# First maxima of a two-pass attention written into the stack by TensorE, its opening in another order, value products in halves

**Trace summary.** The page is one execution under the profiler, slowest core; times in us unless marked ns, Lnnn a source line. Parts: engine busy times, 40 slices in busy tenths (PEclk is TensorE's granted clock), DMA queues, the critical chain, the costliest instruction groups (busy, mean ns, idle before and its releaser), DMA issues.

```text
span 201.8 us, 3357 instructions
## 1 busy us (share of the span) xinstructions
PE 175.3 (87%) x1065; PEld 86.5 (43%) x1065; DVE 146.5 (73%) x273; ACT 131.2 (65%) x295; POOL 63.1 (31%) x165
## 2 busy tenths in 40 slices
PE   0589979696799699999999999899989999999940
PEld 0257656232434243433334333353446665744520
DVE  2767465996474998989998989549947733399994
ACT  2011475955576688777888787867763466768891
POOL 8996100089931110201111111105400223011662
PEclk9999999999999999999999999999999999999995
DMA  5999514994899000000000000000000000000002
GB/s 146 356 383 338 159 65 124 305 233 126 270 250 208 10 2 2 5 2 3 1 4 1 2 2 2 5 3 0 0 3 2 0 0 3 0 0 0 0 5 107
DMA packets 7388, 15.76 MB, mean 78 GB/s; under 512 B 1226, under 2 KB 3274, under 8 KB 7114
## 3 DMA queue, kind: packets, MB, share of 16 engines
q1 hardware_dynamic: 6282, 11.21, 17.7%
q0 software_dynamic: 1088, 4.33, 8.4%
HBM read 10.68 MB, written 4.72 MB: 76 GB/s over the span
## 4 chain that ended last, share of the span: by engine, by line
PE 59%; issue 12%; DVE 11%; DMA 7%; ACT 5%; POOL 2%; SPq 1%; DVEq 0%; POOLq 0%; ACTq 0%
PE bank L738 11%; PE bank L717 11%; PE bank L934 7%; PE bank L816 6%; PE bank L708 5%; DMA hyper<-in_L_cond_Wdd 4%; DMA Qst<-spare 3%; PE bank L532 3%; PE bank L908 3%; PE bank L724 2%; PE bank L673 2%; PE bank L787 2%; PE bank L634 1%; POOL Vst L410 1%; ACT spare L1056 1%
## 5 line engine op out<-in xcount | busy, mean ns | idle before, releaser
L1415 DVE TENSOR_REDUCE maxes<-bank 128x2 f32<-128x1024 f32 x64 | 75.6, 1220 | 15.1 <-PE bank L708 15.1
L1197 ACT ACTIVATE probs<-bank 128x512 f32<-128x512 f32 x128 | 68.7, 599 | 21.2 <-PE bank L717 20.3
L717 PE MATMUL bank<-Qst,Kst 64*128 64x512 f32 x128 | 45.9, 467 | 3.8 <-DMA Qst<-spare 3.2
L708 PE MATMUL bank<-Kst,Qst 64*128 64x512 f32 x128 | 37.0, 435 | 3.4 <-DVE maxes L1415 3.2
L717 PEld LDWEIGHTS bank<-Qst,Kst 64*128 64x128 f32 x128 | 19.7, 183 | 40.8 <-ACT probs L1197 31.4
L738 PE MATMUL bank<-probs,Vst 128*32 128x512 f32 x256 | 34.1, 605 | 0.0
L410 POOL COPY Vst<-spare 128x36 f32<-128x36 f32 x32 | 6.9, 221 | 50.4 <-PE bank L738 50.3
L708 PEld LDWEIGHTS bank<-Kst,Qst 64*128 64x128 f32 x128 | 17.1, 184 | 8.9 <-DVE maxes L1415 7.4
L934 PE MATMUL bank<-up_T,hT 128*128 128x512 f32 x32 | 14.9, 599 | 0.0
L816 PE MATMUL bank<-hT,gate_hiddenT 128*128 128x512 f32 x32 | 14.9, 599 | 0.0
L532 PE MATMUL bank<-spare,cond_block 128*32 128x128 f32 x128 | 10.0, 456 | 5.4 <-DVE spare L1308 5.4
(11 more groups left out here) (202 smaller groups left out, 270.4 us busy)
## 6 DMA issues: line engine op xcount, KB each, us to landing
hyper<-in_L_cond_Wdd SPq DMA_DIRECT2D x4, 512.0 KB, 5.9
hyper<-in_L_cond_Wdu SPq DMA_DIRECT2D x4, 512.0 KB, 8.4
kept_rows<-Qst SPq DMA_DIRECT2D x8, 256.0 KB, 3.6
kept_rows<-hyper POOLq DMA_DIRECT2D x8, 256.0 KB, 3.9
Qst<-kept_rows POOLq DMA_DIRECT2D x2, 512.0 KB, 7.5
Kst<-kept_rows POOLq DMA_DIRECT2D x2, 512.0 KB, 9.1
Qst<-kept_rows SPq DMA_DIRECT2D x2, 320.0 KB, 4.8
Kst<-kept_rows SPq DMA_DIRECT2D x2, 320.0 KB, 6.0
```

What stands on the lines that cost most here:

```text
L708: mm = pe.matmul(S_BUF[n % 2][:, i * L:(i + 1) * L], Qst[at:at + SEP, pair, t * P:(t + 1) * P], Kst[at:at + SEP, pair, :], start=True, sto ...
L717: pe.matmul(ring_bank(key), Kst[at:at + SEP, pair, c * P:(c + 1) * P], Qst[at:at + SEP, pair, :], start=True, stop=True).then_inc(S["ring_ ...
L1197: act.activation(probs[:, c % 2, j, :], ring_bank(("e", g, c, j)), ACT.Exp, scale=ATTN_SCALE).then_inc(S["ring_done"], 1)
L1415: dve.tensor_reduce(maxes[:, pair % 2, :, t], S_BUF[n % 2][:, :].rearrange("p (q k) -> p q k", k=L), AX_X, ALU.max).then_inc(S["s_maxed"], 1)
```

**Timings so far.**

| what | value |
|---|---|
| time before, median of 3 runs | 208.65 us (204.55 to 209.27) |
| the profiled execution: its time, its span | 203.84 us, 201.8 us |
| busy share of the span: PE, DVE, ACT, POOL | 87%, 73%, 65%, 31% |
| 64 row maxima (L1415 DVE) | 75.6 us busy, 1220 ns each |
| 128 exponentials (L1197 ACT) | 68.7 us busy, 599 ns each |
| 256 instructions of value products (L738 PE) | 34.1 us busy, 605 ns each; chain of waits 11% |
| 80 to 90 us: PE, DVE, ACT busy | 9.79, 9.04, 7.77 us of 10 |
| 110 to 120 us: PE, DVE, ACT busy | 9.79, 9.12, 8.18 us of 10 |
| 45 to 50 us: PE, DVE, ACT busy | 3.06, 3.33, 2.36 us of 5 |
| 50 to 55 us: PE, DVE, ACT busy | 3.52, 2.34, 3.17 us of 5 |
| granted TensorE clock, 0 to 140 us | 1.00 |
| first unit of the first pass starts | 35.01 us |
| value product of block 0 starts, by the chain of waits: group 2, group 3 | 83.00 us, 94.11 us |
| weight loads of one value product (merged, x8) | 0.16 us |

**Computes.**

```python
# x: (2, 512, 128), cond: (2, 32). Four layers, each conditioned on cond:
x = x + up(relu(down(x)))                        # weights are a base plus a product with cond
# attention, 16 heads of 8 channels over 512 tokens, for each of the 2 sequences
h = gamma * rmsnorm(x) + beta
q, k, v = split(h @ W_q.T), split(h @ W_k.T), split(h @ W_v.T)
attn = softmax(sqrt(16 / 128) * einsum('bnqd,bnkd->bnqk', q, k), axis=-1)
x = x + alpha * (einsum('bnqk,bnkd->bnqd', attn, v) @ W_o.T)
x = x + alpha2 * swiglu(gamma2 * rmsnorm(x) + beta2)   # 128 -> 512 -> 128
x = x + quantised_geglu(scale * rmsnorm(x))            # 128 -> 2 * 512 -> 128
out = layernorm(x) * w + b + tanh(cond @ lin_w.T + lin_b), times w, plus b
```

**Patch.** It has five parts. The maxima of pairs 0 and 1 are turned by 8 small matmuls each into the partitions in which the stack has them, and ACT copies them within those partitions; no DMA follows. The order of group 0 is written anew and that of group 1 is written out too, in the order of heads of group 0, with the exponentials' scores earlier among the maxima's. The turned weights 1, 3 and 4, both conditioned rows and the second sequence's values move from group 0 into groups 2 to 4. In the steps from group 2 on, one tile of the second pass goes ahead of each block's first unit of the first pass, and the value products of blocks 1 to 3 of each group are issued in two halves of 256 queries, the second of them behind the block's last tile, where before the whole stood ahead of it (the last block of a group falls into the next group's first step). The two heads of a first-pass unit change places. POOL and ACT follow the new order; small parts of it are left out here.

```diff
@@ -60,17 +60,19 @@
 FIRST_ORDER = [(c, j) for js in ((0, 1), (2, 3)) for c in (0, 1) for j in js] + [(c, j) for c in (2, 3) for j in range(GH)]
-OPENING = [("x", 1, 0), ("x", 1, 1), ("x", 2, 0), ("x", 2, 1), ("norm",), ("max", 0), ("qk", 0), ("qk", 1)]
-AHEAD_OF = {(0, 1, 0): [("max", 1)], (0, 0, 2): [("values",), ("weights", 1)], (0, 1, 2): [("weights", 2), ("rows", 0)],
-            (0, 2, 0): [("max", 2), ("rows", 1)], (0, 2, 2): [("weights", 3)], (0, 3, 0): [("max", 3)],
-            (0, 3, 2): [("weights", 4)]}
-for g in range(1, G - 1):
+OPENING = [("x", 1, 0), ("x", 1, 1), ("x", 2, 0), ("x", 2, 1), ("max", 0), ("norm",)]
+AHEAD_OF = {(0, 1, 0): [("qk", 0)], (0, 0, 2): [("max", 1), ("qk", 1)], (0, 1, 2): [("weights", 2)], (0, 2, 2): [("max", 2)],
+            (1, 0, 0): [("max", 3)], (1, 3, 0): [("max", 4)], (1, 3, 2): [("max", 5)],
+            (2, 0, 0): [("weights", 3)], (2, 2, 0): [("values",)], (3, 0, 0): [("weights", 4)], (3, 2, 0): [("rows", 0)],
+            (4, 0, 0): [("weights", 1)], (4, 2, 0): [("rows", 1)]}
+for g in range(2, G - 1):
     AHEAD_OF[g, 1, 0] = [("max", 2 * g + 2)]
     AHEAD_OF[g, 3, 0] = [("max", 2 * g + 3)]
+ACROSS = 2
 def tiles_of(g):
-    return FIRST_ORDER if g == 0 else [(c, j) for c in range(NT) for j in range(GH)]
+    return FIRST_ORDER if g < 2 else [(c, j) for c in range(NT) for j in range(GH)]
 TURNS = list(OPENING)
@@ -240,6 +242,9 @@
                                 kept_rows[b, o, i, :, :, first:].rearrange("c m a l -> (c m) a l")
                                 ).then_inc(stacked[b][o], 16)
+        def copies_of_maxima(pair):
+            return sum(1 for p in range(pair % 2, pair + 1, 2) if p >= ACROSS)
+
         def ring_bank(key):
             return RING_BANK[TURN[key] % RING]
@@ -323,7 +328,7 @@
             sp.wait_ge(S["stack_fill"], 2)
             stack_rows(sp, 0, 0)
             stack_rows(sp, 0, 1)
-            for pair in range(PAIRS):
+            for pair in range(ACROSS, PAIRS):
                 turn_over(sp, "max", pair)
                 for i in range(2):
                     at = SEP * i + BLOCK
@@ -428,22 +432,25 @@
                 pool.wait_ge(kept[0][o], 16 * len(TERMS))
             fill_stacks(FILLED, PAIRS)
             split_max(1)
-            split_second()
+            split_second(0)
             pool.wait_ge(S["v_evac"], 1)
             stage_values(0, first=True)
-            pool.wait_ge(S["ld_rows"], 16 * 4)
+            split_second(1)
             split_max(2)
             stack_rows(pool, 1, 0)
             stack_rows(pool, 1, 1)
-            turn_over(pool, "rows", 1)
-            for b in range(B):
-                pool.tensor_tensor(shift[:, b, :], rows[:, b, 2, :], row_in[:, 4, :], ALU.add).then_inc(S["tanh_in"], 1)
             split_max(3)
-            for g in range(1, G - 1):
+            for g in range(1, G):
                 stage_values(g)
-                split_max(2 * g + 2)
-                split_max(2 * g + 3)
-            stage_values(G - 1)
+                if g < G - 1:
+                    split_max(2 * g + 2)
+                    split_max(2 * g + 3)
+                if g == 4:
+                    pool.wait_ge(S["ld_rows"], 16 * 4)
+                    turn_over(pool, "rows", 1)
+                    for b in range(B):
+                        pool.tensor_tensor(shift[:, b, :], rows[:, b, 2, :], row_in[:, 4, :], ALU.add
+                                           ).then_inc(S["tanh_in"], 1)
             last_scale_and_shift()
@@ -703,7 +711,7 @@
                 elif n == NT * PB_PAIRS:
                     pe.wait_ge(stacked[1][0], 16 * 2)
                     pe.wait_ge(stacked[1][1], 16 * 2)
-                for i in range(2):
+                for i in (1, 0):
                     at = SEP * i
                     mm = pe.matmul(S_BUF[n % 2][:, i * L:(i + 1) * L], Qst[at:at + SEP, pair, t * P:(t + 1) * P],
                                    Kst[at:at + SEP, pair, :], start=True, stop=True)
@@ -713,7 +721,10 @@
                 at, pair, key = SEP * (j % 2), 2 * g + j // 2, ("e", g, c, j)
                 ring_free(pe, key)
                 if c == 0 and j % 2 == 0:
-                    pe.wait_ge(m_row[pair % 2], 32 * (pair // 2 + 1))
+                    if pair < ACROSS:
+                        turn_over(pe, "max", pair)
+                    else:
+                        pe.wait_ge(m_row[pair % 2], 32 * copies_of_maxima(pair))
                 pe.matmul(ring_bank(key), Kst[at:at + SEP, pair, c * P:(c + 1) * P], Qst[at:at + SEP, pair, :],
                           start=True, stop=True).then_inc(S["ring_filled"], 1)
@@ -721,12 +732,20 @@
                 key = "max", pair
                 ring_free(pe, key)
                 pe.wait_ge(S["m_split"], pair + 1)
+                if pair < ACROSS:
+                    for t in range(NT):
+                        for i in range(2):
+                            at = SEP * i + BLOCK
+                            last = pe.matmul(ring_bank(key)[at:at + PARTS, t * P:(t + 1) * P], max_split[:, pair % 2, i, :, t],
+                                             ident[:, :], start=True, stop=True, tile_position=(0, at), skip_group_check=True)
+                    last.then_inc(S["ring_filled"], 1)
+                    return
                 pe.transpose(ring_bank(key)[0:2 * PARTS * NT, 0:P],
                              max_split[:, pair % 2].rearrange("p j i n -> p (j i n)"), ident[:, :]
                              ).then_inc(S["ring_filled"], 1)
-            def values(g, c):
+            def values(g, c, half=None):
                 pe.wait_ge(S["ring_done"], 1 + max(TURN["e", g, c, j] for j in range(GH)))
                 pe.wait_ge(S["v_staged"], 4 * g + c + 1)
                 if c == 0:
@@ -734,10 +753,12 @@
                         pe.wait_ge(S["ot_evac"], g)
                     else:
                         pe.wait_ge(S["v_evac"], 1)
+                at, end = (0, L) if half is None else (L // 2 * half, L // 2 * (half + 1))
                 for j in range(GH):
-                    mm = pe.matmul(OT_BANK[VW * j:VW * (j + 1), :], Vst[:, c, j, :], probs[:, c % 2, j, :],
+                    mm = pe.matmul(OT_BANK[VW * j:VW * (j + 1), at:end], Vst[:, c, j, :], probs[:, c % 2, j, at:end],
                                    start=c == 0, stop=c == NT - 1, tile_position=(0, VW * j), skip_group_check=True)
-                mm.then_inc(S["pv_done"], 1)
+                if half != 0:
+                    mm.then_inc(S["pv_done"], 1)
             def beside_scores(key):
                 if key[0] == "x":
@@ -763,16 +784,18 @@
             def step(g, beside=None):
                 for c in range(NT):
                     n = 8 * g + UNITS_AHEAD + 2 * c
+                    back = NT * g + c - 1
+                    tile(g, c, 0)
                     if n < 8 * G:
                         scores_for_max(n)
-                    tile(g, c, 0)
                     tile(g, c, 1)
+                    if back % NT:
+                        values(back // NT, back % NT, 0)
+                    tile(g, c, 2)
                     if n < 8 * G:
                         scores_for_max(n + 1)
-                    tile(g, c, 2)
-                    back = NT * g + c - 1
-                    values(back // NT, back % NT)
                     tile(g, c, 3)
+                    values(back // NT, back % NT, 1 if back % NT else None)
                     if beside:
                         beside(c)
@@ -849,44 +872,73 @@
             beside_scores(("x", 2, 1))
             scores_for_max(4)
             scores_for_max(5)
+            beside_scores(("max", 0))
+            scores_for_max(6)
             beside_scores(("norm",))
-            scores_for_max(6)
-            beside_scores(("max", 0))
             scores_for_max(7)
-            beside_scores(("qk", 0))
+            scores_for_exp(0, 0, 0)
+            scores_for_exp(0, 0, 1)
             scores_for_max(8)
+            tile(0, 1, 0)
+            scores_for_exp(0, 1, 1)
+            scores_for_max(9)
+            beside_scores(("max", 1))
+            scores_for_max(10)
             beside_scores(("qk", 1))
-            scores_for_max(9)
-            tile(0, 0, 0)
-            tile(0, 0, 1)
-            scores_for_max(10)
-            tile(0, 1, 0)
-            tile(0, 1, 1)
+            scores_for_exp(0, 0, 2)
+            scores_for_exp(0, 0, 3)
             scores_for_max(11)
-            tile(0, 0, 2)
-            tile(0, 0, 3)
+            tile(0, 1, 2)
+            scores_for_exp(0, 1, 3)
             scores_for_max(12)
-            tile(0, 1, 2)
-            tile(0, 1, 3)
+            scores_for_exp(0, 2, 0)
+            scores_for_exp(0, 2, 1)
+            values(0, 0)
             scores_for_max(13)
-            values(0, 0)
+            tile(0, 2, 2)
+            scores_for_exp(0, 2, 3)
             scores_for_max(14)
-            tile(0, 2, 0)
-            tile(0, 2, 1)
+            values(0, 1)
```

(88 more changed lines are left out.)

**Outcome.** Slower: a run takes 3.0% more time than it did.

The changed kernel takes 211.39 us, median of 4 runs (210.29 to 211.79); the kernel before, in the same comparison, 207.28 us (204.55 to 209.27). The ratio is 1.0305, 95% interval 1.024 to 1.037: slower. It is higher than the ratio of the medians because it leaves out disturbed runs, which raise the median of the kernel before. The profiled execution took 211.09 us, with a span of 209.0 us against 201.8.

What follows compares the result with a forecast made beforehand. PE was taken as the limit from group 2 on, and nothing steadily in the opening. Opening -5.4, moved work +4.2, turn waits +3 and cut products +1.5 gave +3.3 us and a little more: 212.0 us, between 204.5 and 217.

Steps and rivals of the forecast that it cites:

- the steps: From group 2 on: five groups lose 0.64 us each at the maxima's turn, 3 us; products cut in two, near 1.5 us.
- the forecast's sum: Whole kernel: -5.4 + 4.2 + 3 + 1.5 = +3.3 us, and a little more.
- the opening: First unit to group 2's steps: both DMA waits go, order closer to DVE's pace, near 38 us, 5.4 us less.
- the moved work: PE-bound groups: of 4.9 us overlapping busy time moved, about 4.2 us returns where PE has no idle time.
- the two waits on the first maxima's DMAs: Opening: PE stands 1.73 and 1.48 us for these DMAs, DVE behind it; the change takes both out.
- The other side: Steady groups: halves keep them at 11.1 us, only the opening's gain counts, about 204 us; faster by over 2%: 0.23.

**Why the prediction held in direction and range, and which steps failed.**

The forecast was 212.0 us, between 204.5 and 217; 211.39 was measured. That the total was close is luck. Between the two profiled executions the span grew by 7.2 us, not by the 3.3 us of the forecast's sum: the opening came out 6.8 us longer than forecast, and that was offset in part only by the steps, which cost far less. The other 3.9 us hid in the base. The sum was worked out from the trace of an execution of 203.84 us and added to the median of 208.65 us, while the changed kernel's profiled execution (211.09 us) lies near its median.

**The main cause.** The change moves 4.5 us of TensorE work (turned weights, conditioned rows, the second sequence's values) out of the opening into groups 2 to 4, where PE has nearly no idle time. It comes back there in full: in the changed kernel its pieces start to start are 0.58, 1.09, 0.59, 0.84, 0.58 and 0.84 us. The opening that was to pay for it did not become shorter. It took 44.8 us after 43.4. PE stood 2.19 us for POOL's split of pair 2's maxima and 2.90 and 1.18 us for the DMAs of the maxima of pairs 2 and 3, and behind these waits the granted clock was 0.50, the 1.2 GHz level. So the span grew by 5.8 us behind the opening and by 1.4 us in it, and nothing paid for that. That these waits are what made the kernel slower is shown by the kernel in which only they were taken away, with the moved work left where the change put it, by small matmuls for pairs 2 and 3 and by POOL taking both pairs' maxima ahead of the second sequence's keys and stack loads: its opening takes 38.0 us and the kernel 204.83 us, equal to the kernel before within the interval (0.9949 to 1.0026). Taking away a part of them was not enough: with small matmuls for pairs 2 and 3 alone the kernel took 208.28 us, with only pair 2's maxima ahead on POOL 213.46 us.

**Right: the moved work.** The forecast put 4.2 us of it on the path, since PE is busy 9.79 of 10 us in those groups. Measured are 4.5 us by the length of its pieces.

**Wrong: the opening.** The forecast gave it 38 us, 5.4 less than before, because the two waits on the first maxima's DMAs went and DVE and PE each had only 34 us of work. Those two waits did go. The step that failed is the assumption that no others would replace them: the new order wants pair 2's maxima 5.6 us after their DMA was issued (56.20 to 61.77), and gets them only at 64.67, while the transfer engines are full (share 1.01 between 55 and 65 us). In the kernel before PE takes up pair 2's maxima 10 us after it turned them, and never stands for them. From the PE timeline of the kernel before, the turn of pair 2's maxima and the first score that needs them:

```profile
57.38 0.28 PE L724 MATMUL bank<-ident,max_split 128*16 128x128 f32 x1
...
67.33 0.41 PE L717 MATMUL bank<-Qst,Kst 64*128 64x512 f32 x2
```

POOL stood in the way as well: it split and issued the second sequence's keys (51.56 to 54.86) ahead of pair 2's maxima, which had been ready at 50.67. The busy sums said what the opening could take, and only the order of POOL's instructions and the moment of each DMA said what it would. The 38 us were reached as soon as these waits were gone, so the bound was right and its use as a forecast was not.

**Wrong: the steps.** The forecast charged 0.64 us a group for the turn of the maxima that now directly follows the value product, and 1.5 us in all for products cut in two. Both costs are in the trace. The turn waits 0.87 us in each of five groups, against 0.21 before, and two halves take 1.14 us start to start where a whole takes 0.99. But a group without moved work grew only from 11.11 to 11.34 us. The forecast took a PE that is recorded as busy for a PE that has no slack. A block with a whole product took 2.61 us before (82.94 to 85.55, with a weight load in it that waits 0.42 us for ACT to empty a bank); a block with two halves takes 2.47 (116.89 to 119.36), so three blocks give back 0.42 us. Less the 0.66 us more that the turn waits, that is the 0.23 us by which such a group grew. The value products that bound the block of the kernel before:

```profile
82.94 1.07 PE L738 MATMUL bank<-probs,Vst 128*32 128x512 f32 x8
...
85.55 1.06 PE L738 MATMUL bank<-probs,Vst 128*32 128x512 f32 x8
```

The weight load between them (timeline of PEld, kernel before):

```profile
85.11 0.18 PEld L717 LDWEIGHTS bank<-Qst,Kst 64*128 64x128 f32 x1 [0.42 <-ACT probs L1197]
```

And of the changed kernel:

```profile
116.89 0.64 PE L758 MATMUL bank<-probs,Vst 128*32 128x256 f32 x8
...
118.12 0.64 PE L758 MATMUL bank<-probs,Vst 128*32 128x256 f32 x8
...
119.36 0.64 PE L758 MATMUL bank<-probs,Vst 128*32 128x256 f32 x8
```

Where work was moved in, the new steps cost nothing. With the steps as they were before, and all else as in the changed kernel, it took 212.31 us, and its four groups from group 2's first turn to group 6's took 49.5 us against 49.3. In the old steps the moved work costs more than its own length: with the move alone made on the kernel before, those four groups grew by 5.0 us for pieces of 3.9 us, while in the changed kernel each group is longer than the 11.34 us of the one without moved work by just the length of its pieces (1.68, 1.43 and 0.84 us). Why the old steps make it dearer was not tested.

**The other side.** The forecast named halves that keep ACT and the ring supplied as the strongest way to a faster kernel, with 204 us. Part of that mechanism was there (a block 0.14 us shorter, and moved work that costs no more than its length), but too small to pay for the moved work, and the opening's gain, its other half, was missing.

**The sum.** Forecast: -5.4 + 4.2 + 4.5 = 3.3 us, where five waits of 0.64 us and 18 cut products at 0.1 us make 3.2 + 1.8 = 5.0 and not 4.5. Measured in the span: +1.4 for the opening and +5.8 for all behind it, 7.2 us. By the length of its pieces 4.5 of the 5.8 are moved work and 1.3 are left for the steps; measured against the old steps the new ones cost nothing over four groups. So how the 5.8 divide depends on which part is taken first, and only their sum is firm.

The Trainium skill bears on two points. Its page "DMA: Bandwidth & Descriptors", section "Issuing engines are not separate DMA queues", says that DMAs issued from different engines run on the same transfer engines and interleave. The trace agrees: pair 2's maxima, two DMAs of 4 KB that SP issued from 56.20 on, were awaited until 64.67, while the transfer engines moved 2.1 MB (250 GB/s, share 1.04), nearly all of it issued by POOL; in the kernel before, pair 0's were there 5 us after their issue (42.77 to 47.74, share 0.65). Its page "TensorE: Matmul & The Clock Gate", Part 1, says that the gate halves the array's clock after PE has been idle and restores it after PE has been busy. The trace agrees: 0.50 behind each of the three long waits, and 1.00 from the start to 140 us where they were gone.

**What to carry to other kernels.**

Before work is moved out of a stretch with idle time into a full one, find what holds that stretch: the move costs its full time at once, and the gain comes in full only when every wait behind the first is gone as well. Whether the move itself pays is not shown: no run has an opening without waits and the work left in it. An engine that issues DMAs and waits for their landing in its own program order, as POOL does here, is a hidden serial resource: put the short results that others wait for ahead of those waits, and check the next one before counting on the gain. A recorded busy share near 1 (0.98 in the groups of the kernel before) is no proof that an order can't be tightened; compare start-to-start times of a repeated block.

**What the runs showed of the hardware.**

The granted clock made waits more expensive than their length. In the changed kernel PE worked 5.52 of the 6.7 us between 65.8 and 72.5 at a granted clock of 0.50. Three value products behind the waits took 1.93, 1.64 and 1.55 us where one at full clock takes 1.07, 1.9 us more in all. Removing 6.3 us of waits, at the price of 16 records of small matmuls (1.04 us) for one 0.28 us transpose in each of two pairs, brought 6.8 us in the opening. Not every wait lowers the clock: in the profiled execution of the kernel before, PE stood 1.73 and 1.48 us in the opening and the granted clock stayed at 1.00.

The 16 records of the small matmuls of a pair, each with 2 weight columns and 128 others, take 1.04 us, 65 ns each. Score products whose neighbours lie in the other half of the partitions follow each other faster than their own recorded length of 0.39 to 0.50 us: in the changed kernel one of the second pass and one of the first both start at 88.03, and four take 0.66 us until the next value product starts (88.69), where two alone take 0.44 (47.17 to 47.61).
